# Attention tail: unweighted probabilities, with the weights spread by diagonal products and applied to the head results

## The diff under test

The transposes now take the exponentials as they come, and wait for `pe_` alone. Beside them, VectorE multiplies the identity by weight over sum into one 114 x 114 diagonal matrix for each head (`diag`). TensorE multiplies a constant matrix of ones and zeros (`half`) with these, which spreads the weight of each token and head over the 64 partitions of that head (`weights`). VectorE copies the result to `wide` and later multiplies the head results by it, as they go from PSUM to SBUF. The values are laid out with 64 columns of zeros beside each head (`val` is twice as wide), so that heads 0 and 1 are accumulated in one region on 128 partitions, and head 2 comes out beside it in the same bank; one operation for each frame then takes all three. Copies of the values change engines: frame 0's goes to VectorE, frame 1's to ScalarE. The fill ahead of the transposes goes from 5 to 2 products. The first of the three stores is issued by ScalarE. At the start GpSimd clears `val` and sets `half` in place of clearing part of `att`.

```diff
--- before.py
+++ after.py
@@ -52,7 +52,7 @@
 POOL_AT = (6, 7, 11, 15)
 SPREAD0 = (0, 2, 4)
 FILL = {1: 2, 2: 1}
-LAST_FILL = 5
+LAST_FILL = 2
 END_FILL = (1, 1)
 LOOP_FILL = {9: 12, 10: 8, 11: 9, 12: 4}
 CONV_PE = 2
@@ -140,7 +140,10 @@
         qk01 = sb("qk01", [128, 2, NT])
         qk2 = sb("qk2", [HD, 2, NT])
         g1 = sb("g1", [CM, NT])
-        val = sb("val", [T, B, E * HD])
+        val = sb("val", [T, B, 2 * E * HD])
+        wide = sb("wide", [128, B, 2 * T])
+        diag = sb("diag", [T, B, E, T])
+        half = sb("half", [T, 3 * HD])
         att = sb("att", [128, B, 2, T])
         gate = sb("gate", [T, 9, B, E])
         gsm = sb("gsm", [T, 4, B])
@@ -241,7 +244,7 @@
 
             return TAPS0.index((k, i)) + 1
 
-        names = ("val0 val1 head att01 att2 mask_bias rstdS masked sc1 lnA lnO conv00 conv01 ld_pat ld_wtok0 ld_wtok1 ld_96 "
+        names = ("wide wt val0 val1 head att01 att2 mask_bias rstdS masked sc1 lnA lnO conv00 conv01 ld_pat ld_wtok0 ld_wtok1 ld_96 "
                  "ld_txt ld_win ld_winz ld_128 ld_wdt ld_wout ld_tail const zero_col ones cen tap warm minus eye "
                  "patch tok cenA sqA varA varT lnT rstdT rstdA inp xinc conv conv2 diagc0 diagc1 cv1 xcs xp rows0 rows1 "
                  "c_out c_in0 c_in1 c_in2 c_in3 negA0 negA bt bT0 bT1 D0 D1 turn dT0 dT1 dT2 dTd dx skip "
@@ -279,8 +282,6 @@
                     sp.dma_start(cbc[:, d, n0:n1, :],
                                  c_rows[d:d + 1, n0:n1, :].to_broadcast([128, n1 - n0, NT]))\
                       .then_inc(s["c_in%d" % (2 * d + k)], 16)
-            sp.wait_ge(s["fin0"], 1)
-            sp.dma_start(out[:, :, 0:T], fin[:, :, 0:T]).then_inc(s["outd"], 16)
             for m in range(CK):
                 sp.wait_ge(s["fin1"], m + 1)
                 sp.dma_start(out[:, m, T:2 * T], fin[:, m, T:2 * T]).then_inc(s["outd"], 16)
@@ -307,8 +308,11 @@
             gp.memset(xnO[:], 1.0).then_inc(s["ones"], 1)
             gp.memset(g1[:], 1.0).then_inc(s["ones"], 1)
             gp.wait_ge(s["ones"], 3)
-            gp.memset(att[HD:128, :, 1, :], 0.0).then_inc(s["attz"], 1)
-            gp.wait_ge(s["attz"], 1)
+            gp.memset(val[:], 0.0).then_inc(s["attz"], 1)
+            gp.memset(half[:], 0.0).then_inc(s["attz"], 1)
+            gp.wait_ge(s["attz"], 2)
+            gp.memset(half[:, HD:2 * HD], 1.0).then_inc(s["attz"], 1)
+            gp.wait_ge(s["attz"], 3)
             gp.wait_ge(s["ld_128"], 16)
 
             def diagonals(dst, src, sem):
@@ -562,17 +566,19 @@
             ac.activation(gate[:, 4, :, :], gate[:, 2, :, :], ACT.Exp).then_inc(s["gex"], 1)
             numerators(0)
             numerators(1)
-            ac.wait_ge(s["vp"], 1)
-            ac.activation(val[:, 0, :], bank(VALUES[0], T, E * HD), ACT.Copy).then_inc(s["val0"], 1)
             for b in range(B):
+                if b:
+                    ac.wait_ge(s["vp"], 2)
+                    ac.wait_ge(s["attz"], 1)
+                    ac.activation(val[:, 1, :].rearrange("p (e x h) -> p e x h", e=E, x=2)[:, :, 0, :],
+                                  bank(VALUES[1], T, E * HD).rearrange("p (e h) -> p e h", e=E), ACT.Copy).then_inc(s["val1"], 1)
                 ac.wait_ge(s["ptp"], b + 1)
                 ac.activation(flat(probT[:, b, :, :]), bank(PROB_T[b], T, E * T), ACT.Copy).then_inc(s["pte"], 1)
-            for b in range(B):
-                ac.wait_ge(s["head"], 2 * b + 1)
-                ac.activation(att[0:HD, b, 1, :], bank(PROB_T[b], HD, T, E * T), ACT.Copy).then_inc(s["att2"], 1)
             ac.wait_ge(s["mix"], CK)
             ac.activation(fin[:, :, 0:T], bank(MIX[0][0][0], CP, CK * T).rearrange("p (m t) -> p m t", t=T), ACT.Copy)\
               .then_inc(s["fin0"], 1)
+            ac.wait_ge(s["fin0"], 1)
+            ac.dma_start(out[:, :, 0:T], fin[:, :, 0:T]).then_inc(s["outd"], 16)
 
         @block.vector
         def _(ve):
@@ -807,20 +813,31 @@
 
             def weighted(b):
 
-                ve.tensor_tensor(prob[:, b, :, :], prob[:, b, :, :],
-                                 rscl[:, b, :].rearrange("p (e o) -> p e o", o=1).to_broadcast([T, E, T]), ALU.mult)\
-                  .then_inc(s["pn"], 1)
-
-            for b in range(B):
                 ve.wait_ge(s["pe_"], E * (b + 1))
                 link(ve.reciprocal(rscl[:, b, :], rsum[:, b, :]))
                 link(ve.tensor_tensor(rscl[:, b, :], rscl[:, b, :], wexp[:, b, :], ALU.mult))
-                weighted(b)
-            ve.wait_ge(s["vp"], 2)
-            ve.tensor_copy(val[:, 1, :], bank(VALUES[1], T, E * HD)).then_inc(s["val1"], 1)
+                ve.tensor_tensor(diag[:, b, :, :], ident[0:T, 0:T].rearrange("p (o t) -> p o t", o=1).to_broadcast([T, E, T]),
+                                 rscl[:, b, :].rearrange("p (e o) -> p e o", o=1).to_broadcast([T, E, T]), ALU.mult)\
+                  .then_inc(s["pn"], 1)
+
+            def widened(b):
+
+                ve.wait_ge(s["wt"], b + 1)
+                ve.tensor_copy(wide[:, b, :], bank(HEADS[b], 128, 2 * T, 2 * T)).then_inc(s["wide"], 1)
+
+            weighted(0)
+            ve.wait_ge(s["vp"], 1)
+            ve.wait_ge(s["attz"], 1)
+            ve.tensor_copy(val[:, 0, :].rearrange("p (e x h) -> p e x h", e=E, x=2)[:, :, 0, :],
+                           bank(VALUES[0], T, E * HD).rearrange("p (e h) -> p e h", e=E)).then_inc(s["val0"], 1)
+            weighted(1)
+            widened(0)
+            widened(1)
             for b in range(B):
-                ve.wait_ge(s["head"], 2 * b + 2)
-                ve.tensor_copy(att[:, b, 0, :], bank(HEADS[b], 128, T)).then_inc(s["att01"], 1)
+                ve.wait_ge(s["head"], b + 1)
+                ve.wait_ge(s["wide"], b + 1)
+                ve.tensor_tensor(flat(att[:, b, :, :]), bank(HEADS[b], 128, 2 * T), wide[:, b, :], ALU.mult)\
+                  .then_inc(s["att01"], 1)
             for m in range(CK):
                 ve.wait_ge(s["mix"], CK + m + 1)
                 ve.tensor_copy(fin[:, m, T:2 * T], mixed(1, m)).then_inc(s["fin1"], 1)
@@ -1129,7 +1146,7 @@
                 values(b)
 
             def transposed(b):
-                pe.wait_ge(s["pn"], b + 1)
+                pe.wait_ge(s["pe_"], E * (b + 1))
                 for e in range(E):
                     last = pe.transpose(bank(PROB_T[b], T, T, e * T), prob[:, b, e, :], ident[0:T, 0:T])
                 last.then_inc(s["ptp"], 1)
@@ -1143,15 +1160,24 @@
 
                 pe.wait_ge(s["pte"], b + 1)
                 pe.wait_ge(s["val%d" % b], 1)
-                mm(bank(PROB_T[b], HD, T, E * T), val[:, b, 2 * HD:3 * HD], probT[:, b, 2, :], True, True).then_inc(s["head"], 1)
+                pe.wait_ge(s["wide"], b + 1)
                 for e in range(2):
-                    last = mm(ps[HD * e:HD * (e + 1), HEADS[b], 0:T], val[:, b, HD * e:HD * (e + 1)], probT[:, b, e, :],
-                              True, True)
-                last.then_inc(s["head"], 1)
+                    mm(bank(HEADS[b], 128, T), val[:, b, HD * e:HD * (e + 2)], probT[:, b, e, :], e == 0, e == 1,
+                       skip_group_check=True)
+                mm(bank(HEADS[b], 128, T, T), val[:, b, 4 * HD:6 * HD], probT[:, b, 2, :], True, True,
+                   skip_group_check=True).then_inc(s["head"], 1)
+
+            def weights(b):
+
+                pe.wait_ge(s["pn"], b + 1)
+                for e in range(2):
+                    mm(bank(HEADS[b], 128, T, 2 * T), half[:, HD * (1 - e):HD * (3 - e)], diag[:, b, e, :], e == 0, e == 1,
+                       skip_group_check=True)
+                mm(bank(HEADS[b], 128, T, 3 * T), half[:, HD:3 * HD], diag[:, b, 2, :], True, True,
+                   skip_group_check=True).then_inc(s["wt"], 1)
 
             def mix(b):
 
-                pe.wait_ge(s["att2"], b + 1)
                 pe.wait_ge(s["att01"], b + 1)
                 for m in range(CK):
                     col = slice(m * CP, (m + 1) * CP)
@@ -1159,15 +1185,17 @@
                     mm(mixed(b, m), wp[:, 0, col], att[:, b, 0, :], False, True, skip_group_check=True)\
                       .then_inc(s["mix"], 1)
 
-            pe.wait_ge(s["attz"], 1)
+            pe.wait_ge(s["attz"], 3)
             for m in range(CK):
                 residual(0, m)
             residual(1, 0)
             keep_warm(LAST_FILL, PROB_T[1])
             transposed(0)
             transposed(1)
+            weights(0)
             pe.wait_ge(s["val0"], 1)
             residual(1, 1)
+            weights(1)
             heads(0)
             heads(1)
             mix(0)
```

## The program it belongs to

```python
gate = softmax(relu(x @ Wg1 + bg1) @ Wg2 + bg2)
top_w, top_i = top_k(gate, 2);  top_w = softmax(top_w)
for e in range(3):
    ve = x @ Wv[e] + bv[e]
    att = masked_softmax(qe @ ke.T * scale, mask)      # (114 x 114)
    ys.append(att @ ve)
w_e = sum(one_hot(top_i, E) * top_w[..., None], axis=-2)
combined = (stack(ys) * w_e[..., None]).reshape(B, T, C)
h = h + combined @ Wp + bp
```

## The kernel as it stood

| what | us |
|---|---|
| median of 3 runs | 115.88 |
| lowest to highest | 115.76 to 122.34 |
| the profiled execution's own time | 115.39 |
| its span, slowest core (cores 111.7 to 113.6) | 113.6 |
| PE busy in the span | 101.8 (90%) |
| DVE busy | 78.1 (69%) |
| ACT busy | 70.3 (62%) |
| POOL busy | 65.3 (57%) |
| share of PE in the chain that ended last | 70% |

### Profiler output for the unedited kernel

The page is one execution under the profiler, slowest core; times in us unless marked ns, Lnnn a source line. Parts: engine busy times, 40 slices in busy tenths (PEclk is TensorE's granted clock), DMA queues, the critical chain, the costliest instruction groups (busy, mean ns, idle before and its releaser), DMA issues.

```text
span 113.6 us, 1976 instructions; the slowest of 8 cores (111.7 to 113.6 us)
## 1 busy us (share of the span) xinstructions
PE 101.8 (90%) x699; PEld 71.6 (63%) x699; DVE 78.1 (69%) x136; ACT 70.3 (62%) x179; POOL 65.3 (57%) x62
## 2 busy tenths in 40 slices
PE   5998999769899999999899999999999889999940
PEld 2376876455447666777675657676767677758730
DVE  0003176689996985699999998889888932679410
ACT  4000458979499998899995999998000013948510
POOL 8400940530299999796656999998989900400000
PEclk9999999999999999999999999999999999999997
DMA  3989930038500000288200000000000000000010
GB/s 97 207 217 263 202 71 24 19 117 324 220 6 0 0 6 5 54 180 339 85 6 3 0 0 0 0 6 0 0 0 0 0 6 0 3 3 0 0 40 22
DMA packets 3626, 7.16 MB, mean 63 GB/s; under 512 B 1552, under 2 KB 2483, under 8 KB 3360
## 3 DMA queue, kind: packets, MB, share of 16 engines
q1 hardware_dynamic: 3616, 7.04, 22.3%
HBM read 6.83 MB, written 0.20 MB: 62 GB/s over the span
## 4 chain that ended last, share of the span: by engine, by line
PE 70%; DVE 11%; ACT 6%; issue 5%; POOL 3%; DVEq 0%; POOLq 0%; ACTq 0%
PE ps L831 68%; DVE hs L670 6%; POOL hc L355 3%; ACT dA L408 2%; DVE dt L702 1%; ACT spl L417 1%; ACT spe L415 1%; DVE spr L695 1%; ACT spe L413 1%; PE ps L1134 1%; DVE zT L719 0%; DVE dtu L706 0%; POOL warm L295 0%; PE ps L1063 0%; DVE spr L774 0%
## 5 line engine op out<-in xcount | busy, mean ns | idle before, releaser
L670 DVE TENSOR_TENSOR_SCAN hs<-dA,ps 128x456 f32<-128x456 f32 x48 | 49.9, 1087 | 6.4 <-ACT dA L408 4.3
L355 POOL TENSOR_TENSOR hc<-hs,cbc 128x912 f32<-128x912 f32 (+1 forms) x26 | 46.5, 1801 | 6.7 <-DVE dtu L706 3.1
L408 ACT ACTIVATE dA<-dt,negA 128x226 f32<-128x226 f32 x96 | 37.3, 475 | 1.9 <-DVE dt L702 1.3
L831 PE MATMUL ps<-D,early 57*128 57x228 f32 x192 | 28.8, 394 | 2.1 <-DVE hs L670 1.1
L831 PE MATMUL ps<-c,hc 128*114 128x128 f32 x192 | 25.9, 278 | 0.7 <-POOL hc L355 0.7
L831 PEld LDWEIGHTS ps<-c,hc 128*114 128x114 f32 x192 | 20.4, 135 | 6.6 <-issue 4.0
L831 PEld LDWEIGHTS ps<-D,early 57*128 57x128 f32 x192 | 15.0, 185 | 11.4 <-issue 5.0
L831 PE MATMUL ps<-warm 128*128 128x128 bf16 (+1 forms) x57 | 11.1, 339 | 1.3 <-POOL warm L295 1.3
L341 POOL TENSOR_TENSOR D<-eye,bT 128x456 f32<-128x456 f32 x8 | 7.7, 967 | 7.9 <-DVE dtu L657 6.2
L831 PEld LDWEIGHTS ps<-warm 128*128 128x128 bf16 x57 | 4.6, 108 | 6.3 <-issue 4.7
L524 ACT ACTIVATE zs<-ps 128x342 f32<-128x342 f32 x1 | 0.5, 457 | 12.6 <-PE ps L1063 12.6
(11 more groups left out here) (164 smaller groups left out, 130.7 us busy)
## 6 DMA issues: line engine op xcount, KB each, us to landing
cbc<-c_rows SPq DMA_DIRECT2D x2, 1368.0 KB, 8.9
cbc<-c_rows SPq DMA_DIRECT2D x2, 456.0 KB, 5.0
early<-in_wtok SPq DMA_DIRECT2D x2, 288.0 KB, 4.8
win<-in_win SPq DMA_DIRECT2D x2, 288.0 KB, 7.6
wqk<-in_wqk SPq DMA_DIRECT2D x1, 312.0 KB
wout<-in_wout SPq DMA_DIRECT2D x1, 288.0 KB, 7.3
c<-in_c SPq DMA_DIRECT2D x1, 262.0 KB, 7.1
early<-in_pat SPq DMA_DIRECT2D x1, 216.0 KB, 2.9
```

Source lines behind the costliest of these rows:

```text
L355: gp.tensor_tensor(o.rearrange("p (b n t) -> p b n t", b=n, t=T), x.rearrange("p (b n t) -> p b n t", b=n, t=T), c, ALU.mult).then_inc(s[" ...
L408: ac.activation(dst[:, n, :, lo:hi], bt(dt[:, d, i, :])[:, :, lo:hi], ACT.Exp, scale=negA[:, d, i, q * STATES + n:q * STATES + n + 1]).the ...
L670: ve.tensor_tensor_scan(o, a, b_, 0.0, op0=ALU.mult, op1=ALU.add).then_inc(s["hs"], 1)
L831: return pe.matmul(o, w, x, start=start, stop=stop, **kw)
```

## Expected

In the last 10 us a serial chain over TensorE, VectorE and ScalarE, with TensorE nearly always in it, was taken as the bound. Plus 0.5, minus 0.3 made plus 0.2 us at most: 116.0 us, range 115.2 to 116.7.

## On the chip

The kernel now needs 0.58% more time.

The changed kernel took 116.91 us (median of 20 executions, 115.84 to 120.49) and the kernel before 116.12 us beside it (115.60 to 122.34). The ratio is 1.0058, 95% interval 1.0034 to 1.0082: slower by 0.67 us (0.0058 x 116.12), between 0.4 and 0.95 us. The medians are over all executions, while the ratio leaves out the slow ones, in which cores show a lower granted clock and the time is longer. The profiled execution took 116.11 us, with a span of 114.3 us and cores from 113.0 to 114.3.

The account below looks back on a forecast made before the run.

Parts of the forecast that it names:

- The transposes start earlier and their copies gain 0.3 us: Tail: frame 0's transposes start near 104.6 instead of 105.24; copies of the transposed probabilities end near 106.4, only 0.3 us earlier.
- TensorE runs the weight products for both frames ahead of the head products: Tail, TensorE: three products of 0.17 to 0.2 us each per frame; weights(1) runs to about 106.9, then heads(0).
- The head products take 0.5 us a frame, as before, so that the mix starts 0.5 us late: Tail: heads(0) runs to 107.4, heads(1) ends near 107.9; mix starts near 107.9, 0.5 us later than before.
- The first store on ScalarE's queue gives 0.3 us back: End: first store leaves SyncE's queue, which held it for 0.62 us; overlapping on ScalarE's queue gives back 0.3 us.
- TensorE's granted clock might fall with the fills gone: Tail: clock falls from 1.00 to half, stretching about 4 us to 8, for 120 us; slower by over 2%: chance 0.04.
- More memsets at the start cost nothing: Kernel start: the additional memsets lie in GpSimd's wait of 7 us for the constants and cost nothing.

## Afterwards

### Why the prediction was wrong

It forecast 116.0 us (115.2 to 116.7), a loss of 0.2 us at most, made of 0.5 us lost before the mix and 0.3 us won at the stores. Measured were 116.91 us and a loss of 0.67 us (ratio 1.0058, interval 1.0034 to 1.0082). Some 0.24 us of the distance to 116.91 are not the change's: the kernel before took 116.12 us beside it, and 115.88 when the forecast was made. **The main cause is TensorE's own work in the tail**: the products that spread the weights add 1.3 us to an engine that has hardly any idle time there. With them and their copies left out the kernel was faster than before, at a ratio of 0.9960 (0.9938 to 0.9982), 1.1 us less than the changed kernel, and every step from the head products to the last store came 1.1 to 1.2 us earlier.

Times "after the mark" are counted from the start of the layer norm's scaling `xnO`, as the mean of the eight cores of the profiled execution. The forecast's times are on the clock of the trace before, where the mark is at 97.24.

- *The transposes start earlier and their copies gain 0.3 us.* Right in kind. The transposes started 0.66 us earlier (7.36 after the mark against 8.02, or 104.60 where 104.6 was forecast). The copies gained 0.59 us, twice what was forecast, but the head products were no longer bound by them.
- *TensorE runs the weight products for both frames ahead of the head products.* Right as a mechanism, and its size somewhat low: 0.11 us a record are 0.67 us a frame, where 0.5 to 0.6 were forecast. The head products were forecast at about 106.9 and started at 106.7 (97.24 + 9.49), because frame 1's diagonals were ready at 105.95 instead of 106.1 and TensorE went on without a stop.
- *The head products take 0.5 us a frame, as before, so that the mix starts 0.5 us late.* This step failed. It carried the time of narrow products over to wide ones. Before, each record used 64 columns of values and wrote one half of the partitions. In each frame two pairs of records for different halves began 0.01 to 0.03 us apart and two more followed singly, and 12 records needed 0.86 us; with 0.22 us in which TensorE then waited for VectorE's copy, the mix came 1.08 us after the first. With the zeros that widen `val` each record has all 128 columns, and they follow one another at 0.11 us: 1.34 us, and 0.13 us between the frames for the widened weights, 1.47 us in all. That is 0.39 us more than before, and the mix started 0.77 us late. With the weight products and their copies gone the head products still took 1.43 us, so the wait for the weights is not what makes them long. That the width alone does it rests on the two traces: the run that narrowed only heads 0 and 1 and kept head 2 wide gave 1.42 us and the mix at the same place, with 0.19 to 0.21 us lost at each passage between the forms, and a run with all three narrow was not made.
- *The first store on ScalarE's queue gives 0.3 us back.* This was not borne out, and is not ruled out either. At the queue it gave even 0.6 us, but in the traces the stores took about as much longer to land. With the store put back on SyncE the changed kernel had a ratio of 1.0052 (1.0025 to 1.0079) against 1.0058, and the mean span ended at the same place (16.90 us after the mark). The kernel before with only this move had 0.9981 (0.9956 to 1.0006), a gain of 0.2 us that may be none. So the two runs put the term at 0 to 0.2 us, with intervals that also hold 0.3.
- *TensorE's granted clock might fall with the fills gone.* It did not. Stretches of the changed kernel, us, busy time of PE, PEld, DVE, ACT and POOL, then the granted clock, DMA share and GB/s:

```profile
100.00:104.00 4.00, 3.74 (x28) 3.29 (x27) 3.48 (x20) 2.39 (x13) 0.00 (x0) 1.00 0.00 0
104.00:108.00 4.00, 4.00 (x36) 3.74 (x35) 2.86 (x9) 1.46 (x7) 0.00 (x0) 1.00 0.01 2
108.00:110.00 2.00, 1.79 (x19) 1.60 (x17) 0.84 (x3) 0.36 (x1) 0.00 (x0) 1.00 0.00 0
```

  In all of the tail the clock is 1.00, that is the level of 2.4 GHz, with TensorE busy for 4.00 of 4.00 us.
- *More memsets at the start cost nothing.* The scaling `xnO` starts at 97.05 us on the mean of the cores after and 96.93 before; the difference of 0.12 us is smaller than that between cores of one execution (96.5 to 97.7). The kernel before with only the store moved, which has none of these memsets, has 97.08, and the runs that have them 96.83 to 97.25. So no cost is seen, though one of 0.1 us would not show.

The sum from the traces is: transposes 0.66 us earlier, 1.04 more to the head products (1.3 for the weight products less waits that are gone), 0.39 more for the head products, 0.05 less for the mix, so 0.72 us at the end of the mix. The measured 0.67 us agree. With the first store back on SyncE, where the issues hide nothing, the last issue was 0.73 us late (14.05 after the mark against 13.32) and the loss 0.6 us. In the changed kernel the issues hide all but 0.12 us, and the landing brings it back. There the agreement is rougher than it looks: the mean span ends 1.02 us late (16.90 against 15.88), of which 0.90 us are landing, and the landing differs by up to 1.4 us between the cores of one execution. What lengthens it stays open.

On the pairs of narrow products, the Trainium skill says in "TensorE: Matmul & The Clock Gate", section "Part 3: Packing small matmuls — row/col tiling", that products whose outputs lie on separate strips of the array run at the same time, and start some 4 ns apart. The trace before agrees that such products run side by side, but its pairs begin 0.006 to 0.03 us apart (106.33 and 106.34 for the first two), mostly further than 4 ns.

On the stores, the Trainium skill's "DMA: Bandwidth & Descriptors", section "Anatomy of one DMA — SWDGE (gpsimd) path", puts most of a transfer's fixed 2 us into the receipt of the write by the memory. The section is on transfers that GpSimd issues, and these stores are issued by SyncE and ScalarE. In the changed kernel's trace the last packets move before 111.6 us, and SyncE's wait for the stores lasts 3.4 us from 110.55 on, so some 2.3 us or more pass with no packet moving; the trace does not tell what fills them.

Rows of the changed kernel for this, stretches as above (DMA share and GB/s at the end), then who SyncE waited for:

```profile
111.00:111.30 0.30, 0.00 (x0) 0.00 (x0) 0.00 (x0) 0.00 (x0) 0.00 (x0) 1.00 0.97 251
111.30:111.60 0.30, 0.00 (x0) 0.00 (x0) 0.00 (x0) 0.00 (x0) 0.00 (x0) 1.00 0.15 38
111.60:111.90 0.30, 0.00 (x0) 0.00 (x0) 0.00 (x0) 0.00 (x0) 0.00 (x0) 1.00 0.00 0
```

```profile
SPq L68 <- DMA out<-hT: 3.4, 1, 3.4
```

### What to carry to other kernels

Work that leaves the chain of one engine is paid where it goes: before VectorE's scaling is replaced by products, add up TensorE's queue in that stretch, since products that depend on nothing late still stand in front of those that do. A product padded with zeros to 128 columns is not free where two narrow ones ran side by side; price it from a row of its own form (twelve such records took 1.34 us here, and twelve narrow ones 0.86). And count a store as done when it lands: 0.6 us won at the issuing queue were worth 0 to 0.2 us at the end, as far as the runs can tell.

### What the runs showed of the hardware

- Records of 64-column products on separate halves of the partitions can begin 0.006 to 0.03 us apart. 12 records (two frames of three heads, two pairs and two single records in each) take 0.86 us, and 1.34 us in the 128-column form, where each follows after 0.11 us. When two frames of four narrow and two wide records follow one another, the advantage is gone: starts at the passages are 0.19 to 0.21 us apart, and the whole takes 1.42 us.
- With three stores of 171 KB in all issued over two queues instead of one, the last issue came 0.61 to 0.62 us earlier and the landing lasted 0.5 to 0.6 us longer, in two pairs of kernels (14.05 to 13.44 and 2.85 to 3.46 us; 13.32 to 12.70 and 2.56 to 3.07 us, means of eight cores of one execution each). The last packet moved earlier as well (14.94 to 14.39 and 14.21 to 13.65 us after the mark), so what grew is the time from it to the landing. What holds the landing was not isolated.
